# One transformer layer with routed experts on one core: the last positions' transpose, an exponential and three weight splits take other places in the order of their engines

## What was changed

Three places in the order are changed; no operation is added or taken away.

- On TensorE, the turned tile of the last positions comes behind the fourth pair's strips instead of ahead of them, and its logits come behind the fourth pair's turn back. ScalarE and VectorE take the same order: `strips(3)` ahead of the copies of the last positions' tile, `pair_logits(3)` ahead of the wait for the last positions' logits.
- On ScalarE, the exponential stands ahead of the high halves of units 6 to 8, not between them and those of units 9 to 11.
- On VectorE, the low half of unit 8 is made ahead of the copy of the first block's turned rows, not behind it.

```diff
@@ scalar engine
             second_norm(3)
             strips(2)
             x_turned(3)
+            strips(3)
             act.wait_ge(xt_ps, B // 2 + 1)
             nc.scalar.activation(xt_last[:, 0], ps[:, 2, 0:B], ACT.Copy)
             nc.scalar.activation(xt_last[0:D2, 1], ps[0:D2, 3, 0:B], ACT.Copy).then_inc(xt_sb, 1)
             x_high(B // 2)
-            strips(3)
             act.wait_ge(xlow_ready, B // 2)
             nc.scalar.activation(iota16, bc(C["iota_s"], 2, TILES), ACT.Copy).then_inc(iota_ready, 1)
-            high_parts(*range(6, 9))
 
             act.wait_ge(gap_ready, 1)
             nc.scalar.activation(rs[:, 5], rs[:, 4], ACT.Exp).then_inc(gexp_ready, 1)
-            high_parts(9, 10, 11)
+            high_parts(*range(6, 12))
@@ vector engine
             own.inc(v.memset(lg[:, 2 * B], 0.0))
             own.inc(v.tensor_copy(ids16, C["ids"]))
             own.sync()
+            pair_logits(3)
             dve.wait_ge(last_logit_ps, 1)
             own.inc(v.tensor_copy(lg[0:B, 2 * B], ps[0:B, 2, P:P + NE]))
-            pair_logits(3)
             dve.wait_ge(lg_ready, B // 2)
             own.sync()
@@ vector engine
-            low_parts(6, 7)
+            low_parts(6, 7, 8)
             turned(0, 0)
             gates(0)
-            low_parts(8, 9)
+            low_parts(9)
             turned(1, 1)
             gates(1)
             hidden(0)
@@ tensor engine
             pe.wait_ge(h2_ready, B)
             beside(18)
             turn_x(3)
+            logits_back(2)
+            beside(10)
+            logit_strips(3)
             pe.wait_ge(xlast_ready, 1)
             nc.tensor.transpose(ps[:, 2, 0:B], x_last[:, 0:P], ident[0:B, 0:B])
             nc.tensor.transpose(ps[0:D2, 3, 0:B], x_last[:, P:D], ident[0:B, 0:B]).then_inc(xt_ps, 1)
-            logits_back(2)
-            beside(10)
-            logit_strips(3)
+            logits_back(3)
             pe.wait_ge(xt_sb, B // 2 + 1)
             mm(ps[0:B, 2, P:P + NE], lhsT=xt_last[:, 0], rhs=wga[:, 0:NE], start=True, stop=False)
             mm(ps[0:B, 2, P:P + NE], lhsT=xt_last[0:D2, 1], rhs=wgb[:, 0:NE], start=False, stop=True).then_inc(last_logit_ps, 1)
-            logits_back(3)
```

## What the kernel has to compute

```python
def reference(x, cls_tok, tok weights, attn weights, w_fc, w_proj, w_gate):
    h = tokenizer(x)                      # 8 images, 3 patch levels, Hilbert order -> (8, 256, 192)
    h = concat([cls_tok, h], axis=1)      # (8, 257, 192)
    h = h + long_convolution(layernorm(h))   # kernel of a state-space model, by FFT
    h = h + ffn(layernorm(h))
    return h

def ffn(x, w_fc, w_proj, w_gate):         # C = 192, H = 768, NE = 8 experts, K = 2
    probs = softmax(x @ w_gate)
    top_p, top_i = top_k(probs, 2)        # the two best experts of each position
    top_p = top_p / sum(top_p)
    h = gelu(x @ w_fc[expert])            # for both experts
    o = h @ w_proj[expert]
    return sum over both of o * top_p
```

## Baseline

| what | before |
|---|---|
| median of 3 runs | 333.44 us (333.0 to 334.0) |
| the profiled execution's own time | 333.55 us |
| its span | 331.7 us |
| busy: PE, DVE, ACT, POOL | 280.9, 227.7, 175.9, 173.3 us |
| granted TensorE clock at 126 to 130 us, 130 to 132 us, 132 to 154 us | 1.00, 0.83, 0.50 |
| granted TensorE clock at 154 to 156 us, from 156 us | 0.70, 1.00 |
| DMA busy share at 146 to 148 us, 148 to 150 us, 150 to 152 us | 1.10, 0.24, 0.01 |

### Profiler output for the unedited kernel

One profiled execution on the slowest core, in us unless ns is written; L12 is line 12 of the kernel. 1 busy time (PEld: TensorE's weight loads), 2 busy tenths in 40 slices (PEclk: granted clock), 3 DMA queues, 4 the chain that ended last, 5 costly groups with the idle time before them and its releaser, 6 DMA issues.

```text
span 331.7 us, 7363 instructions
## 1 busy us (share of the span) xinstructions
PE 280.9 (85%) x2480; PEld 218.7 (66%) x2480; DVE 227.7 (69%) x520; ACT 175.9 (53%) x271; POOL 173.3 (52%) x150
## 2 busy tenths in 40 slices
PE   0296896999999996349789999999999999999950
PEld 0295775985555564248567888787788888887840
DVE  3899999779989977698799745444555444544430
ACT  5899992545233586930858644444444444444420
POOL 4777788131020247105167876666666667666431
PEclk9997698999999999556999999999999999999996
DMA  6889297400253505993793232332332323322200
GB/s 181 268 177 327 67 329 266 132 3 0 69 158 109 168 0 164 280 279 101 221 260 50 38 50 43 43 61 36 50 50 36 43 43 49 52 41 26 23 0 0
DMA packets 22960, 35.59 MB, mean 107 GB/s; under 512 B 5206, under 2 KB 16332, under 8 KB 22926
## 3 DMA queue, kind: packets, MB, share of 16 engines
q1 hardware_dynamic: 13262, 26.77, 26.1%
q0 software_dynamic: 8960, 7.25, 14.5%
q10 hardware_dynamic: 704, 1.10, 1.1%
HBM read 29.52 MB, written 7.16 MB: 111 GB/s over the span
## 4 chain that ended last, share of the span: by engine, by line
PE 71%; ACT 11%; DVE 7%; DMA 5%; issue 2%; SPq 1%; POOL 1%; POOLq 0%; DVEq 0%
PE ps L1631 18%; PE ps L1646 11%; PE ps L1654 7%; PE ps L1498 6%; PE ps L1544 6%; PE ps L1641 5%; ACT wroom L683 2%; ACT wroom L694 2%; DMA stage<-w_proj 2%; PE ps L1433 2%; PE ps L1623 2%; PE ps L1365 2%; DVE wroom L1105 2%; DMA out<-sroom,idx 2%; DMA sroom<-a_imag 2%
## 5 line engine op out<-in xcount | busy, mean ns | idle before, releaser
L641 POOL DMA_INDIRECT out<-sroom,idx x40 | 64.1, 1603 | 52.3 <-DVE sroom L1327 33.5
L1631 PE MATMUL ps<-wroom,sroom 128*128 x400 | 71.6, 326 | 2.1 <-DVE sroom L1312 1.8
L1334 DVE SCALAR_TENSOR_TENSOR sroom<-ps,wsc,sroom 128x768 f16<-128x768 f32 x40 | 40.7, 1017 | 39.2 <-ACT sroom L895 39.2
L895 ACT ACTIVATE sroom<-ps,wsc 128x768 f16<-128x768 f32 x40 | 36.0, 901 | 52.2 <-PE ps L1654 52.0
L632 POOL DMA_INDIRECT sroom<-x_rows,idx x40 | 44.4, 1109 | 29.9 <-DVE idx L1302 18.0
L891 ACT ACTIVATE sroom<-ps,wsc 128x768 f32<-128x768 f32 x40 | 36.0, 900 | 39.7 <-PE ps L1631 39.7
L1631 PEld LDWEIGHTS ps<-wroom,sroom 128*128 128x128 f16 x400 | 38.3, 98 | 24.6 <-issue 3.2
L1646 PE MATMUL ps<-wroom,sroom 128*128 x480 | 46.5, 247 | 1.5 <-DVE sroom L1334 1.5
L1646 PEld LDWEIGHTS ps<-wroom,sroom 128*128 128x128 f16 x480 | 37.1, 97 | 5.2 <-issue 2.3
L601 POOL DMA_INDIRECT sroom<-px,id_sb x32 | 35.2, 1100 | 9.8 <-issue 9.8
L608 POOL TENSOR_TENSOR rstd<-veps,mhalf 128x2 f32<-128x2 f32 (+3 forms) x11 | 11.1, 1006 | 53.0 <-DVE veps L1023 53.0
(11 more groups left out here) (274 smaller groups left out, 479.8 us busy)
## 6 DMA issues: line engine op xcount, KB each, us to landing
stage<-w_fc SPq DMA_DIRECT2D x5, 512.0 KB, 4.0
stage<-w_proj SPq DMA_DIRECT2D x5, 512.0 KB, 5.5
stage<-w_proj SPq DMA_DIRECT2D x4, 576.0 KB, 5.9
uroom<-w_fc SPq DMA_DIRECT2D x4, 512.0 KB, 6.5
uroom<-w_proj SPq DMA_DIRECT2D x4, 512.0 KB, 4.4
x_rows<-sroom SPq DMA_DIRECT2D x2, 800.0 KB
sroom<-w_fc SPq DMA_DIRECT2D x4, 384.0 KB, 4.1
sroom<-w_fc SPq DMA_DIRECT2D x8, 192.0 KB, 4.6
```

What stands on the lines that cost most here:

```text
L641: nc.gpsimd.indirect_dma_start(out_rows, bass.IndirectOffsetOnAxis(ap=idx[:, i:i + 1].bitcast(U32), axis=0), o_sb[:, i % O_RING, :], None, ...
L895: nc.scalar.activation(hh[:, par].rearrange("p (k n) -> p k n", k=2), ps[:, 2:4, 0:H // 2], ACT.Copy, scale=h_scale).then_inc(hh_ready, 1)
L1334: v.scalar_tensor_tensor(out=hl[:, par].rearrange("p (k n) -> p k n", k=2), in0=ps[:, 2:4, 0:H // 2], scalar=h_scale, in1=hh[:, par].rearr ...
L1631: ins = mm(ps[:, half, 0:H // 2], lhsT=x3[:, par, x * P:(x + 1) * P], rhs=fc16[:, bass.ds(e * H + (w * N_FC + half * (H // 2)), H // 2)], ...
```

## A guess before measuring

One chain from the last positions' norm to the first block's rows was taken to bound the changed stretch, its savings moving forty PE-bound blocks forward. 1.5 + 1.1 - 0.35 = 2.2 us gave 331.2 us, range 330.4 to 332.7.

## Measured

Change in run time: +1.5%.

| | before | changed |
|---|---|---|
| median | 333.54 us (332.87 to 334.0, 6 runs) | 338.79 us (337.81 to 340.5, 6 runs) |
| ratio to before | | 1.0148 [1.0119, 1.0176] |
| the profiled execution, its span | 333.55, 331.7 us | 339.03, 337.2 us |

The changed kernel is slower by 5.25 us. The first lines are from its page: the span and the chain that ended last. The stores of `x_rows` and the gather now stand in that chain (outside the changed places, lines behind 882 have a number one lower than before: L1622 turns a block's rows, L1630 is the up projection, L1311 the copy of the turned rows).

The account below looks back on a forecast made before the run.

Parts of the forecast that it names:

- Strips into the wait: On TensorE, the fourth pair's strips run inside the 1.92 us wait for the last positions' tile; picks begin 1.5 us earlier.
- Table load out of the chain: On ScalarE, the exponential's table loads during the picks, so all 1.08 us of VectorE's idling go.
- Low half of unit 8: On VectorE, a third low half of 1.41 us delays the copy of the first turned rows by about 0.35 us.
- the stores were judged by the DMA share: Stores the gathers need end at about 148.5 us, ahead of the new `idx` at about 149, taking little.
- The clock as the rival: Clock, 0.50 until about 155 us, recovers later against the blocks; 3.5 us lost gives 334.7 us; slower: chance 0.04.
- the sum: Whole kernel: 1.5 + 1.1 - 0.35 = 2.2 us saved, from 333.44 to 331.2 us.

## Looking back

### Why the prediction was wrong

It said 331.2 us (330.4 to 332.7), faster with a chance of 0.86; measured were 338.79 and, again, 337.68 us, against 333.54 and 333.25 us before.

**The main cause.** The change made `idx` and VectorE's low halves of units 6 and 7 about 2.9 us earlier, but not the stores of `x_rows`, for which the first gather must wait as well. Counted from the norm of the last positions, that gather starts only 0.7 us earlier. The low halves free the buffers for the weight loads of expert 5. So these loads, 1.6 us behind the first gather before, were issued 0.6 to 0.8 us ahead of it, and the gathered rows of the first block came 6.2 to 6.3 us after the gather's start and not within 3.2 us. TensorE idled 5.4 us, its granted clock fell from 1.00 to 0.50, and the first up projection took 3.2 to 3.4 us and not 1.8. With these loads held back until the first rows were turned, the kernel took 334.47 us, 1.0029 of before, with the rest of the change in place: that is 4.3 us below 338.79 us and 3.2 us below 337.68 us, so about three quarters or more of the loss (5.25 and 4.43 us) go with this collision. The blocks that follow give nothing back: the delay is 4.0 us at the end of the first up projection and 4.1 us at the end of the span.

**Strips into the wait: right, its size between 0.9 and 1.7 us.** The prediction had the fourth pair's strips run while TensorE waits for the last positions, and the picks 1.5 us earlier. Counted from the norm of the last positions they begin after 3.84 us and not 5.53: 1.7 us. About 0.8 us of this may not be the order's: with the old order here a second trace (only the low half of unit 8 moved) has 4.72 us, with the strips' matmuls at 0.42 us a group and not 0.66, because the clock had not fallen yet (1.00 and not 0.83 at 130 to 132 us).

**Table load out of the chain: right.** It was said that ScalarE would load the exponential's table during the picks and save 1.08 us. The load starts at 134.79 us, 3.1 us ahead of the exponential, and from the start of the picks to the first gate operation it is 4.30 us, not 5.47: 1.17 us.

**Low half of unit 8: harmless by itself.** Making it ahead of the first rows' copy was charged 0.35 us. Alone on the kernel before it took 333.74 us against 333.53 us, ratio 1.001 [0.9987, 1.0033]. Within the whole change it is not neutral: with it put back the rows came 5.0 us after the gather's start, 1.2 us sooner, since the load that it frees is then issued only behind the first rows' copy.

**The failed step: the stores were judged by the DMA share.** The prediction had the stores that the gathers need end at about 148.5 us, where the DMA share drops, ahead of the new `idx`, so that they would take little of the gain. That was the end of the heavy traffic, not the landing of the last store. In the trace of before, the traffic from 148 to 153 us, in steps of 0.125 us, drops but goes on at about 20 GB/s until 150.2 us:

```profile
GB/s 282 186 122 109 77 117 19 19 26 19 19 19 19 26 19 19 19 6 0 0 0 0 0 0 0 0 0 0 0 0 0 0 0 131 0 0 0 0 0 0
```

The chain of waits of the changed kernel tells it, in the order start, duration, what:

```profile
142.81 9.31 DMA x_rows<-sroom
...
153.02 6.29 DMA sroom<-x_rows,idx
```

The last small store lands 9.3 us after its issue, at 152.1 us, which is 21.9 us after the norm; in the other traces with the new order it is 21.8 to 22.4 us. Before, `idx` was ready at 22.7 us, and the trace named it as the releaser; but with only the low half of unit 8 moved, where `idx` happened to be ready 0.7 us earlier, the gather already waited for the stores. They were the next limit, less than a microsecond away. So of the 2.87 us by which `idx` came earlier, only this difference reached the gather: in the trace of the changed kernel it starts 22.8 us after the norm and not 23.5. Against that second trace with the old order, where it starts after 22.8 us too, nothing was gained.

**What was missing: the loads' side.** The prediction moved VectorE's low halves forward with the chain and asked only what they do to the copy of the rows. Each is also the release of a buffer, and so of a load of 384 or 576 KB. The order of gather and loads was never forced by a wait; it came from both hanging on the same VectorE chain, and it turned round when one of them met another limit. The Trainium skill, page "DMA: Bandwidth & Descriptors", section "Queues, rings and completion order", says that each DMA engine serves the queues that have work in turn, packet by packet. The traces agree as far as they go, though they do not show in which order packets were served: with the loads in flight the same gather took 5.0 to 7.0 us to its rows, without them 3.2 and 3.8, and with the first two loads already out, the third (576 KB), issued 1.9 us behind the gather, went with 1.2 to 1.3 us more. Where the gather stood 1.5 us ahead of the first load, its rows were turned within 2.8 us.

**The clock as the rival: right in kind, wrong in cause.** The strongest way to the other side was said to be a clock that recovers late, at a price of 3.5 us. It recovered in time (1.00 at 154 to 156 us) and fell again because the rows were not there. With 140 unread matmuls in place of 50 the first up projection took 1.80 us with rows that came no earlier, and the kernel took 336.3 us: the clock's share is 1.4 us in the trace, and the rest of the loss from the norm on, 2.4 us by the first rows' turn, is the wait itself.

**What stays open.** With the loads of expert 5 held and TensorE kept busy by 90 matmuls the kernel took 332.86 us, 0.9977 [0.9953, 1.0] of before. So the 2.2 us of the sum are not there even then; the stores of `x_rows` allow about 0.7 us. What sets the 9.3 us of the last store was not tried. The traces show that it is not its issue: the last store was issued between 11.1 and 12.7 us after the norm in the six traces with the new order, and it landed after 21.8 to 22.4 us in all of them. From 130 to 148 us the DMA share is 0.96 to 1.11 in the traces of before and of the changed kernel, so a backlog of weight loads and stores that drains at its own pace is the likely reason; this is not shown.

### What to carry to other kernels

A transfer that waits for two things starts with the later one: before an earlier operand is booked as a gain, find when the other lands, from its own landing in the chain of waits or, where it is not in the chain, from the last of the traffic, and not from where the DMA share drops. When a stretch moves forward, list what each of its instructions releases, loads into freed buffers above all, and ask whether one of them now goes out ahead of a small transfer on which everything waits. If an order matters, force it with a wait; here one wait was worth 3.2 to 4.3 us.

### What the runs showed of the hardware

- A gather of 128 rows whose rows were turned 3.2 and 3.8 us after its start with no loads beside it took 5.0 us with two unit loads (768 KB), the first issued 0.9 us ahead of it, and 6.2 to 7.0 us with three (1.3 MB). With the first of the loads 1.5 us behind it, it took at most 2.8 us.
- The DMA share fell from 1.10 to 0.24 at 148 us in the trace of before, but traffic of about 20 GB/s went on until 150.2 us; in the traces that show the landing of the stores of `x_rows` the last one is at 150.8 to 152.1 us, 9.3 to 9.9 us after its issue in most, 11.3 us in one.
- The granted clock rose from 0.50 to 1.00 during the unread matmuls and fell again behind 4.6 to 5.5 us of idle TensorE, in one run behind 2.3 us and in one behind 1.75 us; the first up projection then took 2.9 to 3.4 us and not 1.80.
- The load of ScalarE's table does not wait for the operand of its function: it started 0.02 us behind the activation ahead of it and 3.1 us ahead of the exponential.
